# A scan kernel: the loop over its middle chunks is written out as straight code on every engine

## The edit

The loop over chunks 1 to 14 becomes a loop of the program that writes the kernel: the body stands 14 times in each engine's code, with the chunk's number as a constant in every wait, offset and address. Order, operations and buffers are those of before.

```diff
                 def on(engine):
                     body(engine, -1, False, True, False)
                     body(engine, 0, True, True, False)
-                    with engine.Fori(1, CHUNKS - 1) as c:
+                    for c in range(1, CHUNKS - 1):
                         body(engine, c, True, True, True)
                     body(engine, CHUNKS - 1, True, False, True)
                     body(engine, CHUNKS, False, False, True)
```

## The computation

```python
def step(h, inp):
    u_t, d_t, b_t, c_t = inp
    dA = jnp.exp(d_t[..., None] * A)
    dBu = (d_t * u_t)[..., None] * b_t[:, None, :]
    h = dA * h + dBu
    y = jnp.einsum('bdn,bn->bd', h, c_t)
    return (h, y)
...
xn = (xf - mu) * jax.lax.rsqrt(var + EPS) * ln_w + ln_b
xz = xn @ in_proj_w.T                        # 512 -> 2048
xin, z = jnp.split(xz, 2, axis=-1)
xs = silu(causal_conv4(xin) + conv_b)        # 1024 channels
x_dbl = xs @ x_proj_w.T                      # dt (32), B (16), C (16)
delta = softplus(dt @ dt_proj_w.T + dt_proj_b)
y = _selective_scan(xs, delta, -exp(A_log), Bm, Cm, D_skip)
out = (y * silu(z)) @ out_proj_w.T
...
x = x + _L0_conv_ref(_gn(x), ...)            # the scan layer
x = x + _L1_conv_ref(_gn(x), ...)            # linear attention, 8 heads
```

## Where the time went without the edit

| | |
|---|---|
| time, median of 3 runs | 5244.64 us (5226.87 to 5246.55) |
| time of the profiled execution | 5233.07 us, span 5231.1 us, mean granted clock 0.965 |
| instructions, all engines | 88902 |
| PE busy | 4528.0 us (87%) |
| DVE busy | 3861.5 us (74%) |
| POOL busy | 3782.1 us (72%) |
| ACT busy | 3494.4 us (67%) |
| instruction queues q8 and q14 | 235 packets, 3.85 MB, and 337 packets, 2.76 MB |

### One profiled run, no edit

How to read it: one execution, slowest core, us unless ns; L and a number is a source line. 1 busy time by engine, 2 the same in 40 slices (tenths; PEclk the granted TensorE clock), 3 DMA queues, 4 the chain that set the end, 5 groups by cost and what they waited for, 6 DMA issues and landing times. The chain is left out here.

```text
span 5231.1 us, 88902 instructions
## 1 busy us (share of the span) xinstructions
PE 4528.0 (87%) x25304; PEld 3301.3 (63%) x25304; DVE 3861.5 (74%) x4157; ACT 3494.4 (67%) x6211; POOL 3782.1 (72%) x3035
## 2 busy tenths in 40 slices
PE   1688989898989898989898989889898998898998
PEld 0366666666666666666666666666666676586786
DVE  4598979888888888888888897979797998212211
ACT  1577777676767777777777776767676776563653
POOL 1388888888787888888878787878787899332322
PEclk9899999999999999999999999999999999999999
DMA  5202020202020202020202011020202020322313
GB/s 210 74 1 82 9 83 9 83 9 83 9 81 11 79 13 79 13 79 13 79 13 68 24 50 40 24 68 4 88 4 88 4 79 9 123 65 97 105 57 113
DMA packets 277100, 290.30 MB, mean 55 GB/s; under 512 B 87376, under 2 KB 166864, under 8 KB 274992
## 3 DMA queue, kind: packets, MB, share of 16 engines
q1 hardware_dynamic: 268080, 266.91, 16.2%
q10 hardware_dynamic: 8448, 16.78, 0.9%
HBM read 246.38 MB, written 37.26 MB: 54 GB/s over the span
## 5 line engine op out<-in xcount | busy, mean ns | idle before, releaser
L739 POOL TENSOR_TENSOR hc<-hs,c_rows 128x512 f32<-128x512 f32 x2048 | 2589.6, 1279 | 707.2 <-DVE hs L685 473.5
L775 PE MATMUL bank<-b_diag,du_t 128*128 128x128 f32 x9216 | 1285.2, 284 | 349.0 <-DVE hs L685 325.1
L685 DVE TENSOR_TENSOR_SCAN hs<-da,carry,bank 128x512 f32<-128x512 f32 x1152 | 1465.7, 1272 | 159.9 <-PE bank L775 85.8
L870 PEld LDWEIGHTS bank<-identity,hc 128*128 128x128 f32 x8192 | 1008.3, 143 | 707.3 <-issue 580.6
L775 PEld LDWEIGHTS bank<-b_diag,du_t 128*128 128x128 f32 x9216 | 1147.7, 196 | 430.5 <-DVE hs L685 391.4
L870 PE MATMUL bank<-identity,hc 128*128 128x128 f32 x8192 | 1232.8, 277 | 50.8 <-ACT sp_l L581 33.9
L685 DVE TENSOR_TENSOR_SCAN hs<-bank,carry,hs 128x512 f32<-128x512 f32 x896 | 1118.7, 1266 | 18.6 <-ACT bank L475 12.2
L475 ACT ACTIVATE da<-delta,neg_a 128x512 f32<-128x512 f32 x1152 | 822.7, 714 | 298.4 <-DVE hs L685 296.9
L475 ACT ACTIVATE bank<-delta,neg_a 128x512 f32<-128x512 f32 x896 | 612.2, 683 | 207.1 <-DVE hs L685 205.1
L670 DVE TENSOR_TENSOR hs<-bank,b_rows 128x512 f32<-128x512 f32 x768 | 520.4, 678 | 119.7 <-ACT carry L453 93.6
L856 PE MATMUL bank<-xs,w_out 128*128 (+1 forms) x1024 | 539.0, 631 | 67.7 <-issue 65.4
(11 more groups left out here) (159 smaller groups left out, 5909.9 us busy)
## 6 DMA issues: line engine op xcount, KB each, us to landing
c_rows<-b_and_c_rows SPq DMA_DIRECT2D x256, 256.0 KB, 7.3
xl<-x SPq DMA_DIRECT2D x48, 1024.0 KB, 5.5
b_diag<-b_diagonals SPq DMA_DIRECT2D x144, 256.0 KB, 7.2
b_rows<-b_and_c_rows SPq DMA_DIRECT2D x112, 256.0 KB, 7.1
c_rows<-in_x SPq DMA_DIRECT2D x8, 2048.0 KB, 8.4
xn<-in_x ACTq DMA_DIRECT2D x16, 1024.0 KB, 9.1
xres<-in_x SPq DMA_DIRECT2D x64, 256.0 KB, 3.2
x<-xres SPq DMA_DIRECT2D x64, 256.0 KB, 2.1
```

The source lines that it names most:

```text
L685: dve.tensor_tensor_scan(hs[:, n % H_RING, :], decay, inflow, carry[:, STATE * j + n:STATE * j + n + 1], ALU.mult, ALU.add).then_inc(h_rea ...
L739: pool.tensor_tensor(hc[:, n % HC_RING, :], hs[:, n % H_RING, :], c_rows[:, n, :], ALU.mult).then_inc(hc_ready, 1)
L775: mm = pe.matmul(x_ps[ring_bank(nn)][:, q * P:(q + 1) * P], du_t[:, jn % 2, q * P:(q + 1) * P], b_diag[:, w, q, :], start=True, stop=True)
L870: mm = pe.matmul(y_ps[:, q * P:(q + 1) * P], hc[:, ns % HC_RING, q * P:(q + 1) * P], identity[:, :], start=ns == 0 and q == 0, stop=ns == ...
```

## Expected

No engine alone bounds a chunk; engines pass scan steps through short buffer rings, and stops of all engines lengthen the path. 5244.6 - 90 (jumps) - 3 (register work) = 5152 us, range 5132 to 5178 us.

## Timing with the edit

The changed kernel took 5154.09 us (median of 4, 5150.79 to 5174.34) against 5240.93 us, median of 4, for the kernel before. The medians differ by 86.8 us. The two profiled executions differ by 5231.1 - 5153.3 = 77.8 us.

The account below looks back on a forecast made before the run.

Parts of the forecast that it names:

- The stop at the jump: At the start of chunk 8, VectorE, TensorE and GpSimd stand 4.5 to 5.1 us, read as fetching code after the jump back.
- all engines stop together: At each jump back the buffer rings drain and every engine stops at once, so the stop is on the end's path.
- The price of a jump: At the loop's end, stop plus ring refilling cost 6.9 us a jump; 13 jumps give 90 us.
- "A few microseconds" for the register work: Register work in the loop, such as ScalarE's 37 ns operation, is mostly hidden behind waits; removing it gains 3 us.
- the same instructions run: In chunks 1 to 14 the change adds nothing to the path, since the instructions run stay the same.
- The way to the other side: Straight code is fetched worse, stopping all engines some 7 us in each of 14 chunks, ending at about 5250 us.

## Looking back

### Why the prediction was right, and where its sum was off

**The main cause.** The kernel became 86.8 us faster mainly because 13 jumps back at the loop's end are gone, after each of which VectorE, TensorE, ScalarE and GpSimd waited 4 to 7 us for their code. With the jumps taken out and all register work kept, the kernel took 5185.3 us against 5238.9 us with the loop: 54 us. The rest, 31 us (5185.3 against 5154.1 us with constants; 24 us by their ratios to the kernel before, 0.9897 and 0.9851), is register work, that is, wait values, offsets and addresses computed from the chunk's number in a register. It is for the most part ScalarE's: with it put back there alone, the kernel took 5172.5 us against 5147.9 us on the same chip.

**The stop at the jump, read from the timeline: right.** The prediction took the 4.5 to 5.1 us that VectorE, TensorE and GpSimd stood at the start of chunk 8, with nothing owed to them by another engine, for the jump back and the bringing of code. After the change the stops are gone. That it is the code and not the jump was shown by asking for the code ahead of it: VectorE's stops fell from 61.1 to 2.6 us in all, TensorE's from 65.4 to 0.6 us, with the jumps still there; and with ScalarE in straight code besides, the kernel took 5168.9 us against 5246.1 us, so that 77 us were won with 13 jumps left on four engines. A kernel without any jump took 5150.5 us beside it. These 18 us, with some 22 us either way, are what may be left for the jumps themselves and the register work of VectorE, GpSimd and SyncE. The trace of before shows the code on its way during a stop: from 2334 to 2341 us, the stop ahead of chunk 8, q8 brought 1 packet and q14 brought 4. Why a jump back brings code anew no run shows; what was measured is the wait of 4 to 7 us at each.

**That all engines stop together, so that one sum holds: right, and it has a second side.** One engine can hold the others, but not each to the same degree. With code fetched ahead on all, but in vain on ScalarE, the kernel took 5232.8 us, only 0.17% less than with the loop. With TensorE alone in a loop it took 5190.1 us: 36 us above straight code (26 us by their ratios to the kernel before), under half of the 86.8 us, while registers alone on TensorE cost nothing that could be seen (5150.5 us). What the prediction left out is the clock: behind 11 of the 13 stops TensorE's matmuls ran at a granted clock of 0.50 for 3.5 us, and one line's matmuls alone lost 2.1 us a jump by it (539.0 against 511.1 us in all). How much of that reaches the end was not separated from the stop.

**The price of a jump, 6.9 us x 13 = 90 us: too high.** This is the term that was mis-sized. It set the mean of the 13 chunks that end with a jump (269.1 us) against the one chunk that leaves the loop by falling through (262.2 us); the two single chunks named beside it as 269.0 and 269.1 us were windows one average chunk long, and really took 266.6 and 269.9 us. Chunks scatter by several us without any jump, 259.2 to 266.5 us in straight code, so one chunk can't give a price to a microsecond. With all register work kept and no jump, the 14 chunks took 264.8 us in the mean: the one chunk was 2.6 us too short a measure, and 13 times that is 34 us. With the jumps alone taken out the time fell by 54 us, 4.1 us a jump, with the interval of that ratio 3 to 5 us. With two chunks in a turn the chunks that end with a jump were 6.7 us longer than their neighbours (270.6 against 263.8 us), but 5.8 us longer than the 264.8 us of the kernel without jumps; chunks 1 to 14 of the two kernels differ by 5.0 us for each of the six jumps in the traces and the medians by 2.5 us, within their scatter of some 3 us either way. The runs leave the price of a jump between some 3 and 5 us.

**"A few microseconds" for the register work: too low.** The prediction gave it 3 us and said that the same instructions run. In fact 12,719 of 88,902 instructions are gone, and they were not hidden behind waits: by the medians they cost 31 us. On TensorE, the busiest engine, no price was seen. On ScalarE, 2,998 more instructions cost 24.6 us. ScalarE answers VectorE in every second scan step and copies each tile's output; with the registers there, VectorE waited 146.3 us in place of 130.8 us for the outputs turned back. That this is the way by which they cost is argued from these waits, and no run changed them alone. The two errors, about 36 us too much for jumps and 28 us too little for registers, nearly cancelled. That the total was met more closely (93 against 87 us) than its parts is luck.

**The way to the other side, that straight code is fetched worse: it didn't come about.** The queues brought 6.61 MB of code with the loop and 4.71 MB in straight code, and in straight code the longest wait of any of the four engines from 5 us before to 3 us after the start of a chunk, over chunks 2 to 14, is 1.62 us.

### What to carry to other kernels

Look at the head of a loop in the timeline: if several engines stand there for microseconds with "issue" as the reason, the price is about one such stop for each turn (here 3 to 5 us for stops of 4 to 7 us). Straight code takes it away, and more work in a turn makes it rarer. It has to be taken away on every engine of the chain: ScalarE's stops alone kept 47.5 of 54 us, TensorE's alone 26 to 36 us. Look at TensorE's granted clock behind such a stop too. Busy share does not tell where register work for wait values costs: it was free on TensorE, busy 87% of the span, and cost 24.6 us on ScalarE, busy 67%; put it back on one engine at a time. A price read from a single odd chunk is only as good as the scatter of chunks: average them, check that a window really begins and ends with the chunk, and set them against a kernel that lacks only the thing priced.

### What the runs showed of the hardware that was not expected

With jumps more code is brought than without them for nearly the same number of instructions run: 6.61 MB for 88,902 in the loop (74 bytes each), 5.52 MB for 88,827 in straight code with registers everywhere (62 bytes each). Registers on TensorE alone change only q8 (195 to 208 packets of 16.4 KB), on ScalarE alone only q14 (186 to 209 packets of 8.2 KB). Between straight code with registers everywhere and the loop, q8 has 235 - 208 = 27 packets more and q14 337 - 258 = 79: in 13 jumps about 2 packets of TensorE's and 6 of the other engines' each, (6.61 - 5.52) MB / 13 = 84 KB a jump. With two chunks in a turn and 6 jumps, q8 has 12 packets more than straight code with registers and q14 has 18: again 2 a jump on q8, but only 3 on q14 (it runs 1,185 instructions fewer, which is a small part of this). Whether this is code brought behind the loop's end and dropped, or parts of packets at its first and last instruction, was not separated.

An instruction at the top of the turn that names the jump to come works unevenly: TensorE's branch fell from 6656 to 383 ns in the median, while ScalarE's stop stayed at 3.9 to 6.4 us.

A stop of 4.1 to 6.0 us on TensorE is followed by the lower clock: 0.50 over the next 3.5 us at 11 of 13 jumps. So a stop costs TensorE more than its own length, 5.0 us and 2.1 us of slower matmuls a jump here.
